# Order of the weighing in window attention, and narrower products with the embedded values in relative attention

## What was changed

In W's plan the weighing of a step (the reciprocal on VectorE and the multiplication on GpSimd) stands in the step itself, after the scaling of rotated rows and before the copies of the step before, where it stood at the start of the next step. `shift` on GpSimd now also waits until the weighings planned ahead of it are done. In R each product with 64 columns of embedded values becomes two products of 32 columns, each into its own strip of 32 rows of the bank and over only those four queries of the tile that the strip holds; the places of the other queries are cleared once at the start of the stage by four products with zeros.

```diff
--- before.py
+++ after.py
@@ -94,12 +94,12 @@
 
 
 
-    def __init__(self, kind, n, k, load, stream, norm, updated, shift, affine, rotations, c=0, w=0, i=0, half=0, which=0, conv=0,
+    def __init__(self, kind, n, k, load, stream, norm, updated, shift, affine, rotations, weighed, c=0, w=0, i=0, half=0, which=0, conv=0,
                  x="", pt=0, hp=0, src="", via="", dst="", gain=None, table=None, name="", u=0, tile=None):
         self.kind, self.n, self.k = kind, n, k
         self.load, self.stream, self.norm, self.shift = load, stream, norm, shift
         self.updated = updated
-        self.affine, self.rotations = affine, rotations
+        self.affine, self.rotations, self.weighed = affine, rotations, weighed
         self.c, self.w, self.i = c, w, i
         self.half, self.which, self.conv = half, which, conv
         self.x, self.pt, self.hp = x, pt, hp
@@ -174,7 +174,7 @@
         step = Step(kind, n, state["tile"], load=state["load"] if load is None else load, stream=state["stream"],
                     norm=lane_norm[lane], updated=tuple(lane_stream),
                     shift=lane_shift[lane], affine=seen.get("affine", 0),
-                    rotations=seen.get("w_add", 0), **more)
+                    rotations=seen.get("w_add", 0), weighed=seen.get("w_weigh", 0), **more)
         if kind == "norm_scale" and more["gain"]:
             seen["affine"] = seen.get("affine", 0) + 1
         if kind == "core":
@@ -343,9 +343,6 @@
             for j in range(len(pairs) + 3):
                 c, at = divmod(j, lane_pairs)
                 r = lane_items + j
-                if 1 <= j <= len(pairs):
-                    lane, i, hp = pairs[j - 1]
-                    add("w_weigh", c=lane, i=i, hp=hp)
                 if lane_items <= r - 1 < C * lane_items:
                     added(r - 1)
                 if j < len(pairs):
@@ -366,6 +363,9 @@
                     length(r)
                 if lane_items <= r - 2 < C * lane_items:
                     scale(r - 2)
+                if j < len(pairs):
+                    lane, i, hp = pairs[j]
+                    add("w_weigh", c=lane, i=i, hp=hp)
                 if c + 1 < C and at in (3, 4, 5, 6):
                     add("w_value", c=c + 1, i=at - 3)
                 if 1 <= j <= len(pairs):
@@ -954,6 +954,10 @@
                 two_tables = (EK_HI, EK_LO)
                 base = s.which * TILES
 
+                for b in (4, 5):
+                    for to in (0, 64):
+                        mm(bank[b][to:to + 64, 0:P], k_("zeros"), ident)
+
                 def spread(t):
                     if t.g % 4 == 0:
                         Q = t.at // 4
@@ -1020,8 +1024,13 @@
                             rows_ = near_right[apart][:, first:first + QG * D_R]
                         else:
                             rows_ = value_table[:, P * D_R * apart + first:P * D_R * apart + first + QG * D_R]
-                        strip = slice(64 * (j % 2), 64 * (j % 2) + 64)
-                        last = mm(o[strip, 0:P], rows_, PT[:, t.slot, max(b, 0), :, t.cols], start=(j < 2), stop=(j + 2 >= len(blocks)))
+                        for part in range(2):
+                            to = 64 * (j % 2) + 32 * part
+                            own = slice(QG // 2 * (1 - part), QG // 2 * (2 - part))
+                            by_head = o[to:to + 32, 0:P].rearrange("p (h q) -> p h q", h=HEADS_R)
+                            last = mm(by_head[:, :, own], rows_[:, 32 * part:32 * part + 32],
+                                      PT[:, t.slot, max(b, 0), :, t.cols][:, :, own],
+                                      start=(j < 2), stop=(j + 2 >= len(blocks)))
                     last.then_inc(sem("r_embedded"), 1)
 
                 def values(T_):
@@ -1817,6 +1826,7 @@
 
             def shift(s):
                 reached(pool, "w_added", s.rotations)
+                reached(pool, "w_weighed", s.weighed)
                 source_ready(pool, s, s.c)
                 if s.n == 0:
                     pool.memset(shifted[half:P, :, 0:1], 0.0).then_inc(sem("first_cleared"), 1)
```

## What the kernel has to compute

```python
score1 = jnp.einsum('bhqd,bhkd->bhqk', qh, kh)
s2 = jnp.einsum('bhqd,qkd->qbhk', qh, rel_k)
attn = jax.nn.softmax((score1 + s2) / scaling, axis=-1)
w1 = jnp.einsum('bhqk,bhkd->bhqd', attn, vh)
w2 = jnp.einsum('qnk,qkd->qnd', se, rel_v)      # se: attn, queries first
out = w1 + w2
```

```python
q, k = rotary_xpos(l2norm(q) * qs, l2norm(k) * ksc)
sim = jnp.where(mask, -big, jnp.einsum('bhwid,bhwjd->bhwij', bq, bk))
attn = jax.nn.softmax(sim, axis=-1)
out = jnp.einsum('bhwij,bhwjd->bhwid', attn, bv)
```

## Baseline

| | |
|---|---|
| profiled execution | 3039.37 us, its span 3037.6 us |
| busy: TensorE, its weight loads | 2790.9 us (92%), 1904.2 us |
| busy: VectorE, ScalarE, GpSimd | 1947.6, 1885.4, 1055.3 us |
| chain that ended last | TensorE 72%, VectorE 10%, ScalarE 7% |
| R's cores, about | 697 to 1190 us and 1310 to 1903 us |
| W, about | 1920 to 2410 us and 2540 to 3020 us |
| idle weight loads of W's transposes (L1119) put down to the weighing (L1903) | 62.7 us, 46 times |

### Its profile

How to read it: one execution, slowest core, us unless ns; L and a number is a source line. 1 busy time by engine, 2 the same in 40 slices (tenths; PEclk the granted TensorE clock), 3 DMA queues, 4 the chain that set the end, 5 groups by cost and what they waited for, 6 DMA issues and landing times.

```text
span 3037.6 us, 58842 instructions
## 1 busy us (share of the span) xinstructions
PE 2790.9 (92%) x21780; PEld 1904.2 (63%) x21780; DVE 1947.6 (64%) x5625; ACT 1885.4 (62%) x4404; POOL 1055.3 (35%) x876
## 2 busy tenths in 40 slices
PE   8889989978999999789999999898899998998997
PEld 5565647537888886378888888455355464554554
DVE  6454636376777775778888887675476324764774
ACT  6666766514666764167777777586587514875774
POOL 2222223203233230064545453354255112552551
PEclk9999999988999998999999999999999999999999
DMA  1010000000000000200000000310111001110210
GB/s 52 3 38 1 12 9 1 4 8 1 2 2 2 2 2 3 72 2 2 2 2 2 2 2 2 123 47 21 40 49 32 22 1 54 49 32 24 51 39 14
DMA packets 35262, 62.83 MB, mean 21 GB/s; under 512 B 11526, under 2 KB 15654, under 8 KB 33830
## 3 DMA queue, kind: packets, MB, share of 16 engines
q1 hardware_dynamic: 34982, 59.07, 7.0%
HBM read 23.48 MB, written 1.15 MB: 8 GB/s over the span
## 4 chain that ended last, share of the span: by engine, by line
PE 72%; DVE 10%; ACT 7%; issue 4%; POOL 3%; SPq 2%; DMA 1%; DVEq 0%; POOLq 0%; ACTq 0%
PE bank L779 62%; PE bank L1004 6%; PE bank L1119 3%; SPq L745 2%; POOL work L1903 2%; ACT bank L1245 1%; ACT work L1237 1%; ACT squared L1247 1%; DVE work L1610 1%; ACT work L1269 1%; DVE centered L1481 1%; DVE normed L1488 1%; ACT work L1361 1%; ACT squared L1241 1%; DVE work L1754 1%
## 5 line engine op out<-in xcount | busy, mean ns | idle before, releaser
L1325 ACT ACTIVATE low<-bank,low 128x512 f32<-128x512 f32 (+23 forms) x384 | 227.4, 593 | 331.0 <-DVE low L1667 326.9
L1237 ACT ACTIVATE low<-bank 128x512 f32<-128x512 f32 (+3 forms) x512 | 425.6, 941 | 0.9 <-PE bank L1004 0.9
L779 PE MATMUL bank<-table_keys,halves 128*128 128x512 f32 (+3 forms) x1536 | 419.1, 381 | 0.6 <-ACT low L1325 0.4
L779 PE MATMUL bank<-work 128*64 128x128 f32 (+6 forms) x4480 | 368.2, 291 | 41.0 <-DVE work L1557 16.1
L1667 DVE TENSOR_REDUCE low<-bank 128x1 f32<-128x512 f32 (+22 forms) x512 | 289.5, 572 | 166.1 <-PE bank L779 161.8
L779 PEld LDWEIGHTS bank<-work 128*64 128x64 f32 (+3 forms) x4480 | 266.8, 145 | 192.3 <-issue 143.5
L1857 POOL TENSOR_TENSOR halves<-squared,const 128x512 fp32r<-128x512 f32 x128 | 135.4, 1058 | 578.4 <-PE bank L779 578.4
L1237 ACT ACTIVATE work<-bank 128x512 f32<-128x512 f32 (+4 forms) x389 | 200.8, 539 | 165.1 <-PE bank L779 63.4
L779 PEld LDWEIGHTS bank<-table_keys,halves 128*128 128x128 f32 x1536 | 245.7, 192 | 55.9 <-issue 33.7
L1903 POOL TENSOR_TENSOR work<-work 128x768 f32<-128x768 f32 x128 | 187.7, 1466 | 193.6 <-DVE work L1758 190.5
L1361 ACT ACTIVATE work<-work 128x192 f32<-128x192 f32 (+1 forms) x512 | 218.8, 431 | 49.1 <-DVE work L1747 49.1
(11 more groups left out here) (198 smaller groups left out, 5900.9 us busy)
## 6 DMA issues: line engine op xcount, KB each, us to landing
work<-work SPq DMA_DIRECT2D x512, 64.0 KB, 2.0
slot<-in_wW SPq DMA_DIRECT2D x4, 1605.5 KB, 6.7
slot<-in_wA SPq DMA_DIRECT2D x4, 837.0 KB, 6.1
table_low<-embv_padded SPq DMA_DIRECT2D x2, 1536.0 KB, 6.3
table<-in_dft SPq DMA_DIRECT2D x1, 3072.0 KB, 11.8
slot<-in_wE SPq DMA_DIRECT2D x2, 584.0 KB, 3.9
const<-in_const SPq DMA_DIRECT2D x1, 1094.5 KB, 5.0
squared<-in_x SPq DMA_DIRECT2D x4, 256.0 KB, 6.1
```

Of the source, the lines that this page charges most:

```text
L779: return pe.matmul(o, l, r, start=start, stop=stop)
L1237: return act.activation(dst, src, ACT.Identity)
L1325: act.activation(PR[t.G % 4][:, 0:n], bank[t.G % 2][:, 0:n], ACT.Exp, bias=NBR[:, t.G % 4:t.G % 4 + 1], accum_out=RSR[:, t.G % 8:t.G % 8 + ...
```

## Expected

The prediction took TensorE to set the pace in both R stages, and a weighing loop in W's last lane. From 3053.8 us it took 85 for R and 28 for W, giving 2941 us, between 2895 and 2995.

## Timing with the edit

Run time went down by 3.5%.

The kernel takes 2945.9 us after the change (median of four runs, 2938.89 to 2957.77), 3055.2 us before in the same session; the ratio is 0.9651, 95% interval 0.9613 to 0.9688, so 107 us less by the ratio (the two medians lie 109 us apart). The profiled execution's span is 2940.6 us.

A forecast was written before the change was run, and what follows sets the result against it.

The forecast's parts named there:

- the sum: Whole kernel: 3053.8 us less 85 us for R and 28 us for W gives 2941 us.
- two terms of R: Both R stages: up to 143 us off TensorE, and six tenths of it, 85 us, reaching the time.
- W's term: W: 28 us saved, out of 62.7 us of weight-load idleness put down to the weighing.
- The cause in R: Both R stages: TensorE sets the pace, busy 558.26 of 560 us, and the narrower products take up to 143 us off it.
- The term for the old products: Two R stages: 2304 embedded-value products at 102 ns per instruction, 235 us on TensorE.
- The price of the new ones: Two R stages: 4608 narrower products at the fold products' 20 ns each, 92 us on TensorE.
- The share that would count: R: six tenths of 143 us, 85 us, shortens the stages, as VectorE, busy 81%, runs into its waits.
- The step for W: W's last lane: reciprocal ahead of the copy opens a 3.3 us loop; steps fall to about 3 us, saving 28 us.
- The way to slower: R: strided narrow products don't overlap, cost 102 ns each and add 235 us, giving 3261 us; slower had chance 0.04.

## Looking back

### Why the prediction held, and where its steps failed

The time was forecast at 2941 us and came out at 2945.9. The direction, the stage that gains most and the reason why it gains were right. Three steps under the sum were not, and that the sum came so close is luck: two terms of R were off in opposite directions, and W's term was near for another reason than the one given.

**The cause in R was right: TensorE set the pace, and its products got cheaper.** With the narrower products alone the kernel took 2979.5 us against 3054.7, 75 of the 107 us. This is the main cause of the measured outcome. TensorE's time from start to next start for the products with embedded values fell from 179 to 92 us. Of that, 63 us come from running over four queries (64 moving columns) instead of eight, and 24 us from the narrower strips: with 32-wide strips over all eight queries the kernel took 3001.9 us, only 16 us better than the 3017.9 us with the old products and the same W.

**The term for the old products was mis-sized.** The prediction priced them at 102 ns an instruction, from their share of busy time, 235 us in all, and so expected 143 us off TensorE. A share of busy time counts a product until its modelled end, when what follows has already begun. Start to next start they cost 75 to 80 ns, 179 us in all, and the gain on TensorE was 88 us. The price of the new ones, 20 ns, taken from the busy share of the fold products, is what they cost from start to next start (19.8 to 20.1 ns); by the busy share they came out at 31 ns. So the sum set one measure against another, and its better half was in part luck.

**The share that would count was mis-sized the other way.** The prediction counted six tenths, since VectorE would run into its waits. Of the 88 us, 75 reached the time (65 to 70 by the cores' spans), between seven and nine tenths. The two errors nearly cancel: 85 forecast, 75 measured. VectorE did not become the limit: TensorE stood idle for 7 us of the 1056 us of both R cores before the change and for 15 us of 991 after it. VectorE's wait for scores in the second core fell from 62.6 to 28.9 us, so it came closer. With all but one of the products of a tile left out, TensorE's busy time in the cores fell by another 17 us, their spans by 13 and the median of the runs by 7.5, with VectorE's wait at 18.1 us; that is too little to say where VectorE's limit lies. VectorE's busy time for the same stretch of work was 469.5 us before and 469.6 after. The Trainium skill, TensorEngine Tiling (Array Packing), section Performance Considerations, warns that tiling speeds up TensorE but not the emptying of its banks; the two figures for VectorE agree.

**The step for W named the wrong mechanism.** The prediction said that weighing, transposes, VectorE's copy and the next reciprocal form a loop that the new order opens, and put the gain into the last lane's steps. With the weighing moved only to just behind that copy, the loop still closed, the kernel took 2944.7 us and kept 33 of the 36 us that the stages of W had gained by the traces. What had held the weighing up was its place behind the shift and the norm of the lane before. GpSimd takes its work in the plan's order, and in the last lane TensorE stood 1.84 us behind a shift of 1.25 us. It stood 3.50 us at the norm, where the reciprocal came late behind VectorE's half and GpSimd then added the norm's offsets for 1.56 us. TensorE's products waited 45.4 us for the weighing before the change, 33 of them in the steps behind a shift or a norm, and 11 of these in the second and third lanes, which the prediction put at next to nothing. After the change they waited 2.7 us. With the weighing behind the residual but ahead of shift and norm the kernel took 2950.7 us and kept 33.5 of the 36. Which of shift and norm counts for how much of the time was not run. The size, 28 us forecast and 35 measured with W's part alone, came near because it was taken from the idle time of the weight loads put down to the weighing, 62.7 us, whatever its cause; that idle time is 9.6 us after the change.

**The way to slower did not come.** The strided operands (sixteen groups of four columns) were to cost 102 ns each if they did not overlap; they overlap at 20 ns, as the folds do (18 ns).

### What to carry to other kernels

Price a run of short products by the time from its first start to the start of what follows, not by its share of busy time. Then count the instructions of the fullest strip, for here they set that time: 64 columns of weights split into two strips left the fullest strip as full as it was. Look for moving columns whose results are thrown away: taking them out was worth nearly twice the narrower strips by the cores' spans (44 against 26 us) and more by the runs (56 against 16). A wait that is put down to an engine's instruction doesn't say why that instruction was late: look at what the engine did just before it; here a critical multiplication stood behind work for another lane. When one engine's share is cut, note how much slack the next one has (62.6 us of waits here before the change, 28.9 after), and check the first engine's idle time before saying that the next one has taken over.

### What the runs showed of the hardware

At a granted clock of 1.00, fp32 instructions over 128 rows that go to one and the same strip of the array start 56 ns apart with 64 moving columns and 109 ns apart with 128, and 109 ns with 64 columns of weights as with 32. Instructions to different strips start 6 to 9 ns apart. The Trainium skill, TensorEngine Tiling (Array Packing), section Key Properties, has it that different tiles can load weights and multiply in parallel, and these spacings agree. On average over the two R cores, with the handovers, an instruction with 64 moving columns takes 20 ns when four strips take turns and 56 to 64 ns when all go to one strip. Splitting the strips of a product without giving each strip fewer columns moved a pair of tiles that meet three blocks from 1.02 to 1.00 us; fewer columns in each strip moved it to 0.57.
